# Attention on one core: masked scores in three SBUF tiles, and the value matmuls of a set in one burst behind a score

## The edit

The mask's result goes to one of three SBUF tiles (`probs`, two before) instead of back to PSUM, and the exponential works in place there. A score waits for the mask of two steps before (was: the exponential); the mask waits for the transposes of three steps before. The value matmuls of a set stand in one burst of 64, two steps behind the place of the turned reciprocal, and in the queue between a score and the transposes of the same step (before: behind the transposes). The turned tiles are six of one step each instead of two of four steps, and the staging for q and k of the first group lies in four of them. At the end of a batch the last burst comes behind the projection of tile 6 instead of on both sides of it.

```diff
@@ -494,14 +494,16 @@
     PARTS = 3
     T_LAG = 2
     R_LAG = HG - 1 + T_LAG
-    AV_LAG = R_LAG + 1
-    BURSTS = 2
+    AV_LAG = R_LAG + 2
+    BURSTS = 1
     BURST_STEPS = HG // BURSTS
-    O_LAG = AV_LAG + HG
+    O_LAG = AV_LAG + 3
     W_LAG = O_LAG + 1
     S_LAG = W_LAG + 3
     EARLY = NT - 2
     ACT_ONLY = HG - 1
+    KEPT = 3
+    TURNED = 6
     RING_BANK, RING = 4, 3
     O_BANK = 7
     with ExitStack() as ctx:
@@ -509,9 +511,9 @@
         q_parts = sb(ctx, "q_parts", [P, HEADS, N], F32R)
         k_parts = sb(ctx, "k_parts", [P, HEADS, N], F32R)
         v = sb(ctx, "v", [P, NT, D])
-        probs = sb(ctx, "probs", [P, 2, N])
-
-        probsT = sb(ctx, "probsT", [P, 2, HG * N])
+        probs = sb(ctx, "probs", [P, KEPT, N])
+
+        probsT = sb(ctx, "probsT", [P, TURNED, NT, P])
         q1_staged = sb(ctx, "q1_staged", [P, 2, N])
         far = sb(ctx, "far", [P, STEPS])
         sums = sb(ctx, "sums", [P, SETS, HG])
@@ -573,12 +575,21 @@
         def staged(g, which):
 
             if g == 0:
-                return probsT[:, 1, 2 * which * N:2 * (which + 1) * N].rearrange("p (w n) -> p w n", w=2)
+                return probsT[:, TURNED - 2 * (which + 1):TURNED - 2 * which].rearrange("p w k q -> p w (k q)")
             return x1[:].rearrange("p (w t) d -> p w (t d)", w=2) if which else q1_staged[:]
 
-        def probsT_of(g):
-
-            return probsT[:, g % 2, :].rearrange("p (h k q) -> p h k q", h=HG, k=NT)
+        def probsT_of(i):
+
+            return probsT[:, i % TURNED]
+
+        def wait_turned_free(engine, b, i):
+
+            if i in (TURNED - 4, TURNED - 2):
+                which = (TURNED - 2 - i) // 2
+                for head in range(HG):
+                    engine.wait_ge((parts_placed, placed_by_pool)[which][head], 16 * HALVES * PARTS * (b + 1))
+            if i >= TURNED and (i - TURNED) % HG == 0:
+                engine.wait_ge(av_done, at(b, SETS, (i - TURNED) // HG + 1))
 
         def slot(i):
             return psum[:, 2 * (i % 2):2 * (i % 2) + 2, :].rearrange("p a n -> p (a n)")
@@ -793,29 +804,21 @@
             def attention(b, last):
                 def take_even(i):
 
-                    s, hh = divmod(i, HG)
-                    if hh == 0:
-                        if s >= 2:
-                            act.wait_ge(av_done, at(b, SETS, s - 1))
-                        if s == 1:
-                            for head in range(HG):
-                                wait_placed(act, head, b + 1)
+                    wait_turned_free(act, b, i)
                     act.wait_ge(turned, at(b, 2 * STEPS, 2 * i + 1))
-                    act.activation(probsT_of(s)[:, hh, 0:TPH, :].rearrange("p k q -> p (k q)"),
+                    act.activation(probsT_of(i)[:, 0:TPH, :].rearrange("p k q -> p (k q)"),
                                    psum[:, ring_bank("even", i), :], ACT.Copy).then_inc(act_taken, 1)
 
                 def take_odd(i):
 
                     s, hh = divmod(i, HG)
                     act.wait_ge(turned, at(b, 2 * STEPS, 2 * i + 2))
-                    act.activation(probsT_of(s)[:, hh, TPH:NT, :].rearrange("p k q -> p (k q)"),
+                    act.activation(probsT_of(i)[:, TPH:NT, :].rearrange("p k q -> p (k q)"),
                                    psum[:, ring_bank("odd", i), :], ACT.Copy).then_inc(act_taken, 1)
 
                 def exponentiate(i):
                     act.wait_ge(masked, at(b, STEPS, i + 1))
-                    if i >= 2:
-                        act.wait_ge(turned, at(b, 2 * STEPS, 2 * (i - 1)))
-                    act.activation(probs[:, i % 2], slot(i), ACT.Exp, bias=far[:, i:i + 1], scale=-1.0,
+                    act.activation(probs[:, i % KEPT], probs[:, i % KEPT], ACT.Exp, bias=far[:, i:i + 1], scale=-1.0,
                                    accum_out=sums[:, i // HG, i % HG:i % HG + 1]).then_inc(probs_ready, 1)
 
                 def take_recip(s):
@@ -894,21 +897,17 @@
                 def add_mask(i):
                     dve.wait_ge(mask_ready, MASK_PARTS)
                     dve.wait_ge(scores_done, at(b, STEPS, i + 1))
+                    if i >= KEPT:
+                        dve.wait_ge(turned, at(b, 2 * STEPS, 2 * (i - KEPT + 1)))
                     dve.sem_inc(passed, 1)
-                    dve.tensor_tensor_reduce(slot(i), slot(i), mask[:, i // HG % NT, :], 1.0, FAR, ALU.add, ALU.min,
+                    dve.tensor_tensor_reduce(probs[:, i % KEPT], slot(i), mask[:, i // HG % NT, :], 1.0, FAR, ALU.add, ALU.min,
                                              far[:, i:i + 1]).then_inc(masked, 1)
 
                 def take_odd(i):
 
-                    s, hh = divmod(i, HG)
-                    if hh == 0:
-                        if s >= 2:
-                            dve.wait_ge(av_done, at(b, SETS, s - 1))
-                        if s == 1:
-                            for head in range(HG):
-                                wait_placed(dve, head, b + 1)
+                    wait_turned_free(dve, b, i)
                     dve.wait_ge(turned, at(b, 2 * STEPS, 2 * i + 2))
-                    dve.tensor_copy(probsT_of(s)[:, hh, TPH:NT, :].rearrange("p k q -> p (k q)"),
+                    dve.tensor_copy(probsT_of(i)[:, TPH:NT, :].rearrange("p k q -> p (k q)"),
                                     psum[:, ring_bank("odd", i), :]).then_inc(dve_taken, 1)
 
                 def reciprocals(s):
@@ -1081,7 +1080,7 @@
                     if i < 2:
                         pe.wait_ge(v_ready, at(b, VF, 2 * i + 2))
                     else:
-                        pe.wait_ge(probs_ready, at(b, STEPS, i - 1))
+                        pe.wait_ge(masked, at(b, STEPS, i - 1))
                     for half in range(HALVES):
                         ins = pe.matmul(psum[:, 2 * (i % 2) + half, :], q_parts[0:PARTS * HD, head, qt * P:(qt + 1) * P],
                                         k_parts[0:PARTS * HD, head, half * BANK:(half + 1) * BANK], start=True, stop=True)
@@ -1109,7 +1108,7 @@
                         for t in range(TPH):
                             kt = half * TPH + t
                             ins = pe.transpose(psum[:, ring_bank(kind, i), t * P:(t + 1) * P],
-                                               probs[:, i % 2, kt * P:(kt + 1) * P], ident[:])
+                                               probs[:, i % KEPT, kt * P:(kt + 1) * P], ident[:])
                         ins.then_inc(turned, 1)
 
                 def turn_recip(s):
@@ -1130,7 +1129,7 @@
                         for hh in range(HG):
                             head = HG * (s // NT) + hh
                             ins = pe.matmul(psum[hh * HD:(hh + 1) * HD, O_BANK, 0:P],
-                                            v[:, kt, head * HD:(head + 1) * HD], probsT_of(s)[:, hh, kt, :],
+                                            v[:, kt, head * HD:(head + 1) * HD], probsT_of(HG * s + hh)[:, kt, :],
                                             start=(kt == 0), stop=(kt == NT - 1))
                     if part == BURSTS - 1:
                         ins.then_inc(av_done, 1)
@@ -1147,6 +1146,8 @@
                 for i in range(STEPS + T_LAG):
                     if i < STEPS:
                         score(i)
+                    if i >= AV_LAG and (i - AV_LAG) % BURST_STEPS == 0:
+                        attend((i - AV_LAG) // HG, (i - AV_LAG) % HG // BURST_STEPS)
                     for f in late.get(i, ()):
                         project_qk(b, f)
                     if i > W_LAG + HG * (SETS - NT) and (i - W_LAG - 1) % HG == 0:
@@ -1157,14 +1158,11 @@
                         turn_recip((i - R_LAG) // HG)
                     if i >= W_LAG + HG * (SETS - NT) and (i - W_LAG) % HG == 0:
                         project((i - W_LAG) // HG - (SETS - NT), range(0, DC // 2))
-                    if i >= AV_LAG and (i - AV_LAG) % BURST_STEPS == 0:
-                        attend((i - AV_LAG) // HG, (i - AV_LAG) % HG // BURST_STEPS)
                     if i >= STEPS and not last:
                         turn_x1(b + 1, i - STEPS)
 
+                project(NT - 2)
                 attend(SETS - 1, 0)
-                project(NT - 2)
-                attend(SETS - 1, 1)
                 if not last:
                     turn_x1(b + 1, 2)
                     turn_x1(b + 1, 3)
```

## The program it belongs to

```python
def _L1_gnn_ref(x, adj, Wq, bq, Wk, bk, Wv, bv, Wo, bo):
    q = (x @ Wq + bq).reshape(b, n, H, HD)      # b=8, n=1024, H=8, HD=32
    k = (x @ Wk + bk).reshape(b, n, H, HD)
    v = (x @ Wv + bv).reshape(b, n, H, HD)
    scores = jnp.einsum('bqhd,bkhd->bhqk', q, k) / jnp.sqrt(jnp.float32(HD))
    scores = scores + (1.0 - adj)[None, None, :, :] * -1000000000.0
    attn = jax.nn.softmax(scores, axis=-1)
    out = jnp.einsum('bhqk,bkhd->bqhd', attn, v).reshape(b, n, d)
    return out @ Wo + bo

x = _layernorm(x + _L0_gnn_ref(x, adj, L0_gnn_weight, L0_gnn_bias), axis=-1)
x = _layernorm(x + _L1_gnn_ref(x, adj, ...), axis=-1)
```

## Where the time went without the edit

| | us |
|---|---|
| median of 3 runs | 1501.71 (1500.27 to 1503.78) |
| profiled execution, its own time | 1503.13 |
| span of the profiled execution | 1501.3 |
| TensorE matmuls busy | 1451.3 (97%) |
| TensorE weight loads busy | 1218.6 (81%) |
| VectorE busy | 1160.8 (77%) |
| ScalarE busy | 1091.2 (73%) |
| GpSimd busy | 354.4 (24%) |

### One profiled run, no edit

How to read it: one execution, slowest core, us unless ns; L and a number is a source line. 1 busy time by engine, 2 the same in 40 slices (tenths; PEclk the granted TensorE clock), 3 DMA queues, 4 the chain that set the end, 5 groups by cost and what they waited for, 6 DMA issues and landing times.

```text
span 1501.3 us, 40072 instructions
## 1 busy us (share of the span) xinstructions
PE 1451.3 (97%) x15936; PEld 1218.6 (81%) x15936; DVE 1160.8 (77%) x2425; ACT 1091.2 (73%) x2001; POOL 354.4 (24%) x546
## 2 busy tenths in 40 slices
PE   7999999899999999999999999999999999999997
PEld 6888888688878887888788878887788878887886
DVE  5544345798778887888788868896888688878887
ACT  4221212799779976998699859985998689867986
POOL 6232332211142114211421142104211331123110
PEclk9999999999999999999999999999999999999999
DMA  6112322700081007200630045003600270017000
GB/s 214 57 56 67 101 84 76 206 2 2 7 201 49 2 2 187 67 2 2 158 98 2 2 129 126 2 2 86 169 2 2 70 185 2 2 39 188 2 2 29
DMA packets 70833, 100.67 MB, mean 67 GB/s; under 512 B 10624, under 2 KB 53248, under 8 KB 70656
## 3 DMA queue, kind: packets, MB, share of 16 engines
q1 hardware_dynamic: 64512, 85.62, 20.9%
q0 software_dynamic: 6144, 12.60, 3.3%
HBM read 31.07 MB, written 16.78 MB: 32 GB/s over the span
## 4 chain that ended last, share of the span: by engine, by line
PE 70%; issue 11%; SPq 6%; POOL 5%; ACT 4%; DVE 3%; DMA 2%; POOLq 0%; DVEq 0%
PE psum L1111 27%; PE psum L1086 18%; PE psum L1132 17%; SPq L647 6%; PE psum L1055 2%; POOL x_lo L206 2%; PE psum L422 2%; DMA q_parts<-probsT 2%; ACT probs L818 2%; PE psum L1046 2%; POOL xin L211 1%; PE psum L1118 1%; POOL h L739 1%; PE psum L1023 1%; DVE psum L898 1%
## 5 line engine op out<-in xcount | busy, mean ns | idle before, releaser
L898 DVE CUSTOM_DVE_ANT_0 psum<-psum,mask 128x1024 f32<-128x1024 f32 x512 | 628.6, 1228 | 133.1 <-issue 116.7
L818 ACT ACTIVATE probs<-psum,far 128x1024 f32<-128x1024 f32 x512 | 572.9, 1119 | 63.6 <-DVE far L898 57.4
L1111 PE MATMUL psum<-ident,probs 128*128 128x128 f32 x4096 | 533.2, 272 | 0.5
L1111 PEld LDWEIGHTS psum<-ident,probs 128*128 128x128 f32 x4096 | 472.8, 141 | 68.8 <-issue 20.9
L1086 PE MATMUL psum<-k_parts,q_parts 96*128 96x512 f32 x1024 | 365.7, 438 | 23.5 <-DMA q_parts<-probsT 10.6
L804 ACT ACTIVATE probsT<-psum 128x512 f32<-128x512 f32 x512 | 304.9, 595 | 28.2 <-PE psum L1111 26.6
L1132 PE MATMUL psum<-probsT,v 128*32 128x128 f32 x8192 | 276.7, 276 | 3.1 <-ACT probsT L811 3.1
L911 DVE COPY probsT<-psum 128x512 f32<-128x512 f32 x384 | 259.9, 677 | 0.0
L1132 PEld LDWEIGHTS psum<-probsT,v 128*32 128x32 f32 x8192 | 208.2, 109 | 46.0 <-issue 44.8
L1086 PEld LDWEIGHTS psum<-k_parts,q_parts 96*128 96x128 f32 x1024 | 154.5, 189 | 84.6 <-issue 56.6
L721 POOL TENSOR_TENSOR recip_wide<-recip,ones 128x128 f32<-128x128 f32 x128 | 51.3, 401 | 640.2 <-DVE recip L916 640.2
(11 more groups left out here) (97 smaller groups left out, 1612.5 us busy)
## 6 DMA issues: line engine op xcount, KB each, us to landing
q_parts<-probsT SPq DMA_DIRECT2D x192, 64.0 KB, 2.9
k_parts<-probsT POOLq DMA_DIRECT2D x192, 64.0 KB, 2.7
q_parts<-q_staged SPq DMA_DIRECT2D x96, 128.0 KB, 2.7
k_parts<-x SPq DMA_DIRECT2D x96, 128.0 KB, 2.7
xin<-in_x SPq DMA_DIRECT2D x8, 1024.0 KB, 6.5
x_rows<-h SPq DMA_DIRECT2D x8, 1024.0 KB, 8.6
x<-x_rows SPq DMA_DIRECT2D x8, 1024.0 KB, 7.5
h<-x_rows SPq DMA_DIRECT2D x8, 1024.0 KB, 5.9
```

The source lines that it names most:

```text
L818: act.activation(probs[:, i % 2], slot(i), ACT.Exp, bias=far[:, i:i + 1], scale=-1.0, accum_out=sums[:, i // HG, i % HG:i % HG + 1]).then_ ...
L898: dve.tensor_tensor_reduce(slot(i), slot(i), mask[:, i // HG % NT, :], 1.0, FAR, ALU.add, ALU.min, far[:, i:i + 1]).then_inc(masked, 1)
L1111: ins = pe.transpose(psum[:, ring_bank(kind, i), t * P:(t + 1) * P], probs[:, i % 2, kt * P:(kt + 1) * P], ident[:])
```

## A guess before measuring

The prediction took TensorE, busy 80.00 of 80 us, as the bound. About 0.36 us saved in each of 128 sets gives 46 us; less some 10 us for batch ends and waits, it forecast 1465 us, between 1449 and 1489.

## Timing with the edit

The edit cost 1.0% of the run time.

The kernel after the change takes 1518.01 us (1516.89 to 1520.15), against 1502.7 us of the kernel before in the same runs: ratio 1.0103, 95% interval 1.0091 to 1.0116. It is slower by 15.3 us. The profiled execution took 1520.15 us, its span is 1518.3 us.

A forecast was written before the change was run, and what follows sets the result against it.

The forecast's parts named there:

- The border saved: TensorE, value matmuls: one burst fewer per set saves about 0.36 us, 46 us over 128 sets; new borders cost like old.
- The bridging: ScalarE and VectorE, each with about 0.35 us or more left per set, get through the 1.9 us burst on queued work.
- the third tile and the earlier free slot: Third SBUF tile and the slot free behind its mask provide queued work to bridge a burst of 1.9 us.
- the 10 us that it took off: Some 10 us deducted from the 46 us saving, for the unsplit last burst at a batch's end and steps that wait.
- A link out of the loop: Scores on TensorE: the next score no longer waits for an exponential, which helps bridge the burst; no separate size given.
- The way to the other side: ScalarE and VectorE run dry in the burst; TensorE waits 0.25 us at two of four transposes: set 8.05, kernel 1520 us.
- The exponential's input: Mask writing SBUF and exponential reading it: whether either gets faster moves little, as neither sets the end.

## Looking back

### Why the prediction was wrong

**What set the time.** I predicted 1465 us; the change made the kernel slower (1518.0 us against 1502.7) because TensorE, which before had no wait for another engine inside a set of four steps, now waits once in each. While the burst of 64 value matmuls runs (1.88 us), no score and no transposes are made. The score behind it comes late by the burst and by the transposes in between (1.02 us), and its mask (1.23 us), its exponential (1.24 us on the chain) and a copy (0.49 us) must end before TensorE can turn it. From the score's end at 658.43 us to those transposes at 661.75 that is 3.3 us, and TensorE has only about 2.8 us of other work in the meantime. The chain (burst, transposes, score, mask, exponential, copy, transposes, score) closes on itself in 8.22 us, where a set without an output projection (a plain set) took 7.89 us before. Two runs show that this chain is the cause. A copy of 128x512 added on ScalarE once in a set, in front of the exponential on that chain, cost 61.7 us; the same copy, as often, in front of the exponential that runs beside the burst cost 3.6 us. And with the burst cut into two of 32, both still behind a score, the waits were gone and the kernel took 1488.4 us (0.9908 of before).

Two other ways from the end of the burst to the same exponential are nearly as long, and no run separates them. VectorE copies a half of the transposes behind the burst (658.00 to 658.69 us) right in front of the mask. ScalarE works without a pause from 657.57 us, with a copy, an exponential and a copy, and is free at 659.78, only 0.07 us before the mask ends at 659.85. All three ways begin when the burst is over.

**The border saved: right.** I forecast that one burst fewer saves about 0.36 us a set, to 7.55 us. No run has a plain set of that length, but the chain lets it be worked out. When the second score behind the burst is done (659.78 us), TensorE still has transposes, the turned reciprocal and a score to do, so it is ready for the transposes that come late at 659.78 + 0.88 + 0.11 + 0.47 = 661.24 us. They start at 661.75 and take 1.06 instead of 0.88 us: 0.51 + 0.18 = 0.69 us of wait, and 8.22 - 0.69 = 7.53 us. The bursts with what they lengthen behind them: before, 2 x (1.01 + 0.19) = 2.40 us a set, after, 1.88 + 0.14 = 2.02 us, so 0.38 us saved. The Trainium skill, "TensorEngine Tiling (Array Packing)", Key Properties, says that changing the tiling mode drains TensorE. The traces agree that a border costs time on the side behind the burst, 0.14 us on the chain where transposes follow and 0.19 where scores follow; that it is a drain they do not show.

**The bridging: this step failed.** The prediction added up idle time in a set (0.35 us left for ScalarE, as much for VectorE) and said that the third tile and the earlier free slot would bridge the burst. The sum of work was right and is not what counts: after the change ScalarE is busy for 70.4 us in 80, less than the 72.7 before, and it takes a further copy of 0.6 us a set for 3.6 us in all. What was not drawn up is the order. ScalarE stands idle for 0.79 us at the end of the burst and is late right behind it: next in its queue is the copy of transposes that come behind the burst, and the exponential that TensorE will wait for needs the score behind the burst. (The exponential in between had its input at 655.49 + 1.21 = 656.70 us and ran only at 658.06, behind that copy; to turn the two round was not tried, and by the 0.07 us above it would bring little alone.) From the rows of before this could be added up: the mask 1.23, the exponential 1.12 and a copy are 2.9 us and more from a score to its transposes, against two scores and two transposes (2.7 us) ahead of them in the queue once the burst has moved out from between. In the prediction's sum the failed term is the 10 us that it took off for waits and batch ends. The waits alone come to 0.69 us in nine sets of each of the 8 batches, 50 us, and the sets with a projection lost what they saved as well.

**A link out of the loop: right in kind, underrated in size.** The forecast had the score freed from the exponential as a help. It is what keeps the loss small: with the long burst alone, and masked scores in PSUM as before, the kernel took 1605.2 us (1.0678), a set of 8.93 us with two scores that wait for exponentials. The SBUF part alone, with the two short bursts in their old places, took 1504.7 us (1.0018). So the parts are not additive: the SBUF part costs 3 us where TensorE does not wait, and is worth 87 us where the burst is long.

**The copy and the ring of three banks: not seen.** Of the chain 0.49 us is a copy of another step, for whose end TensorE has to wait only because the turned reciprocal between the two steps pushes both onto one PSUM bank. With the reciprocal one place later the kernel took 1496.1 us (0.9959), 22 us less: 0.27 us of the plain set came back, and no more, since the second half of the transposes still needs that copy. The small gain over the kernel before does not come from the sets, which take 7.95 us (7.89 before) and 8.61 with a projection (8.61): it comes from the ends of the batches.

**The way to the other side.** The prediction's strongest way to a slower kernel named the right kind of event, TensorE waiting for exponentials behind the long burst, with a set of 8.05 us and a kernel of 1520 us, and slower had a chance of 0.08. The measured form is one wait of 0.69 us, not two of 0.25. That 1520 is close to the measured 1518 is an accident, for it adds 0.16 us to all 128 sets. The plain sets lose 0.33 us each, and there are nine from burst to burst in a batch: 8 x 9 x 0.33 = 24 us. The sets with a projection are even (8.62 us against 8.61). By the chain, what the border saves there is eaten by a wait for the residual on VectorE, which empties the projection's bank of the ring and stands behind the late mask; no run tested that. The rest is regained at the ends of batches, which the prediction had put among the costs: from the start of the last burst but one to the end of the last the trace has 723.77 - 714.51 = 9.26 us, and from the same set's first burst before 716.39 - 705.57 = 10.82. Of these 1.56 us some 0.47 are a score that the new order only puts ahead of the burst, so about 1.1 us a batch, 9 us in all, are gained, and 24 - 9 = 15 us are left.

**The exponential's input.** I said that its place moves little, as it does not set the end. It now stands on the chain, but the difference is small: the exponential grew from 1119 to 1148 ns reading SBUF instead of PSUM, and the mask shrank from 1228 to 1215 ns writing SBUF. The Trainium skill, "VectorE: DVE Perf Modes", the section on the TRN2 errata, gives ScalarE a fixed 224 cycles from SBUF against 172 from PSUM; the direction agrees, and the measured 29 ns is less than an estimate by those figures (52 cycles at its 1.2 GHz, 43 ns).

### What to carry to other kernels

An engine with idle time in the sum can still be the one that is waited for: before putting short pieces of the bounding engine's work into one long piece, add up the path from the last thing it produces before the piece, and the first behind it, through the other engines and back, and compare it with what stands in its own queue in between. Splitting the piece took the waits away here, but also gave up the border that the long piece saves. Where tiles of different kinds share a ring of buffers, look which pair a rare member pushes onto one buffer; to move that member by one place is cheap, and was worth 22 us here.

### What the runs showed that I had not expected

The same copy on ScalarE (0.64 us by its row) cost 0.5 us a set in one place and nothing that a set's 8.22 us shows in the other, in a kernel in which no engine but TensorE is busy over 90% of the time. And the order of the value matmuls changes the border's price a little: a burst between a score and transposes costs 1.01 + 0.14 us on the chain, behind transposes and before a score 1.01 + 0.19. By that and by nothing else seen in its chain, the kernel with two short bursts behind scores has a set of 7.82 us instead of 7.89. With 0.08 us in the sets with a projection as well (8.53 against 8.61), that is some 9 of the 13 us by which it beats the kernel before; where the rest arises was not looked into.
